# A Kronecker product in tiles of 32 rows: how a layer's first two products are laid on TensorE

## The chip, the cores and the metric

The kernel is one program on one core of a Trainium2 chip. The metric is the device time of one execution in microseconds (us). The core's engines run side by side and wait for each other through semaphores: TensorE (PE) with its weight loads (PEld), VectorE (DVE), ScalarE (ACT), GpSimd (POOL) and SyncE (SP), which issues most transfers. Every engine executes its own list of instructions in order.

## The reference

Four layers run one after the other on 2048 tokens (64 sequences of 32 steps, 128 features), each a recurrent or gated part followed by a feed-forward part with routed experts. Only the feed-forward part of layer 1 matters here, a mixture of 64 experts whose weights are Kronecker products. Eight steps of one sequence make one row of 1024 numbers, so there are 256 rows, each read as a 32 x 32 matrix `xs`. A row takes the two best of the 64 experts:

```
logits = x_flat @ W_router.T
vals, idx = jax.lax.top_k(logits, 2)
probs = jax.nn.softmax(vals, axis=-1)
Ag, Bg = A[idx], B[idx]                      # per row and expert: 64x32 each
Y = jnp.einsum('nkoi,nij,nkpj->nkop', Ag, xs, Bg)
h = jnp.einsum('nkop,nk->nop', Y, probs) * scale + bias   # 64x64 per row
h = gelu(h)                                  # then the same again, 64x64 down to 32x32
```

## The kernel before

Layer 1's feed-forward part is a chain of blocks, each closed by a barrier of all engines: `ru` (router logits and the choice of two), `gu` (`kron_gather`: the chosen experts' A and B tables are fetched by one-hot matmuls into `GA` and `GB`), `up` (`kron_up`, lines 839 to 955, the first Kronecker product), `rd` and `gd` (the same routing and gathering for the second product) and `down` (`down_scan`, the second product and the start of layer 2).

`kron_up` works in 16 turns (`Turns.COUNT`, line 633) of 16 rows: four lanes `n` of 32 partitions, and four rows (`BPT`, index `b`) per lane. A turn `s` has these steps:

1. POOL spreads the rows of turn `s` with a mask (`xm`, line 870).
2. PE brings them into the form 32 x 32 per lane and row (`px`, line 890): 16 matmuls of 128 rows to 32 columns.
3. DVE copies `px` four times side by side under a mask, so that a block-diagonal 128 x 128 matrix per `b` stands in `xd` (line 924).
4. PE multiplies each `xd` with the A tables of both experts (`pv`, line 897): four matmuls of 128 rows and 128 columns, mostly by zeros.
5. DVE weighs `pv` with the probabilities into `vd` (line 933), 1024 wide: each half of the 128 partitions serves two lanes, and `prob` has a second index that puts zeros where the other lane stands.
6. ACT copies this turn's part of `GB` into `gb` (line 948).
7. PE writes the bias into the accumulator `ph` with two bf16 matmuls of 512 columns (lines 907 and 908, high and low part of the bias), and adds `gb` times `vd` with 16 matmuls of 64 rows, 64 columns and 128 moving columns (line 913).
8. ACT applies GELU from `ph` into `H` (line 953).

Within step `s` of its list PE does `px` of turn `s`, `pv` of turn `s-1` and `ph` of turn `s-2`; the buffers are doubled, and `freed` (line 652) waits until the turn two before has been used up. `Turns.run` (line 638) writes out the first four steps and the last two and runs the ones between in a hardware loop of two steps a pass; since the turn's number is then in a register, `GA`, `GB` and `prob` are addressed with `bass.ds`. The blocks `gu` and `down` are written out without a loop.

Every matmul of 32-bit floats stands in the trace as two weight loads and two matmul records, every bf16 matmul as one of each.

Before `up`, at the end of `gu`, DVE scales the probabilities (line 772) and masks them twice (line 775). During `gu`, POOL splits the bias into bf16 parts (`split_bias`, lines 1256 to 1264).

Of the kernel before, what the change touches and what calls it, by code (L numbers as in the profile page):

```python
# [20 lines left out]
P = 128  # L21
# [601 lines left out]
E64 = 64  # L623
# [62 lines left out]
def kron_route(nc, tag, mats, d, K, hotT, prob, probs_dram, cls, scale, turn):  # L686
# [93 lines left out]
def kron_gather(nc, tag, K, tabs, hotT, dst, cls, beside, turn, on_pool=None):  # L780
# [6 lines left out]
    with Memory(nc, tag) as m:  # L787
# [6 lines left out]
        @block.sync  # L794
        def _(sp):
            spread(sp)

        if on_pool is not None:
            @block.gpsimd
            def _(pool):  # L800
                on_pool(pool)
# [37 lines left out]
def kron_up(nc, K, bias, x, bias_down, rows, GA, GB, prob, H, fetch, space):  # L839
# [5 lines left out]
    with Memory(nc, "up") as m:  # L845
        xm = space[:, 0, :].rearrange("p (j b o) -> p j b o", j=2, b=BPT)
        xd = space[:, 1, :].rearrange("p (j b o) -> p j b o", j=2, b=BPT)
        vd = space[:, 2:4, :].rearrange("p j (b k o) -> p j b k o", b=BPT, k=2)
# [4 lines left out]
        s_fetch, s_xm, s_px, s_xd, s_pv, s_vd, s_ph, s_h, s_gb = (  # L853
            m.sem(k) for k in ("fetch", "xm", "px", "xd", "pv", "vd", "ph", "h", "gb"))
# [27 lines left out]
        def _(pe):  # L882
            def step(s, j):
# [9 lines left out]
                if live(v):  # L893
                    pe.wait_ge(s_xd, v + 1)
                    freed(pe, s_vd, v)
                    for b in range(BPT):
                        last = nc.tensor.matmul(pv[:, i, b * P:(b + 1) * P], xd[:, i, b, :],
                                                GA[:, bass.ds(v * W + 2 * b, 2), :].rearrange("p k o -> p (k o)"),
                                                start=True, stop=True)
                    last.then_inc(s_pv, 1)  # L900
                v = s - 2
                if live(v):
                    pe.wait_ge(s_vd, v + 1)
                    pe.wait_ge(s_gb, v + 1)
                    freed(pe, s_h, v)
                    high, low = (piece.rearrange("p (o c) -> p o c", o=1) for piece in (bias[:, 0:E64], bias[0:E64, E64:P]))
# [12 lines left out]
        def _(dve):  # L919
            def step(s, j):  # L920
                if live(s):
                    dve.wait_ge(s_px, s + 1)
                    freed(dve, s_pv, s)
                    nc.vector.tensor_tensor(
                        xd[:, j, :, :].rearrange("p b (n j) -> p b n j", n=4),
                        px[:, j, 0:32 * BPT].rearrange("p (b o j) -> p b o j", b=BPT, o=1).to_broadcast([P, BPT, 4, 32]),
                        K["mn"].rearrange("p (o n j) -> p o n j", o=1, n=4).to_broadcast([P, BPT, 4, 32]),
                        ALU.mult).then_inc(s_xd, 1)
                v, i = s - 1, (j + 1) % 2
                if live(v):  # L930
# [3 lines left out]
                        vd[:, i, :, :, :].rearrange("p b k (m o) -> p (b k) m o", m=2),  # L934
                        pv[:, i, :].rearrange("p (w m o) -> p w m o", w=W, m=1).to_broadcast([P, W, 2, E64]),
                        prob[:, bass.ds(v * W, W), :].rearrange("p k (m o) -> p k m o", o=1).to_broadcast([P, W, 2, E64]),
                        ALU.mult).then_inc(s_vd, 1)
            turns.run(dve, step)

        @block.scalar  # L940
        def _(act):
            nc.scalar.activation(warm[:], K["ident"][:, 0:1], ACT.Gelu)

            def step(s, j):
                v, i = s - 1, (j + 1) % 2
                if live(v):
                    freed(act, s_ph, v)
                    nc.scalar.copy(gb[:, i, :, :].rearrange("p b c -> p (b c)"),
                                   GB[:, bass.ds(v * W, W), :].rearrange("p c o -> p (c o)")).then_inc(s_gb, 1)
                v = s - 2  # L950
                if live(v):
                    act.wait_ge(s_ph, v + 1)
                    nc.scalar.activation(H[:, :, bass.ds(v * W, W)].rearrange("p o w -> p w o"),  # L953
                                         ph[:, j, :].rearrange("p (w o) -> p w o", w=W), ACT.Gelu).then_inc(s_h, 1)
# [238 lines left out]
def kron_moe(nc, x, h, hid, d, S, scratch, tables, table_space, by_slot):  # L1193
    with Memory(nc, "kron") as m:
        cst = m.sb("cst", [P, 5 * P + 34])
        K = {"ident": S["ident"], "zero": S["zero"], "dve_chain": S["dve_chain"], "pr": m.sb("pr", [P, 2, 2]), "pb": m.sb("pb", [P, 4 * BLK]),
             "identb": m.sb("identb", [P, P], BF16), "twice": m.sb("twice", [P, P], BF16)}
# [828 lines left out]
```

## Time and profile before

| | |
|---|---|
| time, median of 3 runs | 819.53 us (817.35 to 821.59) |
| the profiled execution | 819.31 us, span 817.2 us |
| PE busy | 707.7 us, 87% of the span |
| PEld / DVE / ACT / POOL busy | 523.0 / 452.1 / 365.7 / 273.0 us |
| mean granted TensorE clock | 0.933 |
| block `gu` | 328.0 to 358.4 us |
| block `up`, first `px` to last GELU | 360.25 to 427.46 us |
| block `down` starts | 466.7 us |

The span is that of the instructions; the profiled execution's own time is 2.1 us longer. A row of the timeline gives the start, the duration from the first to the last of a run of like instructions, engine, line, operation, the tile written and those read, the shape, the count, and in brackets the engine's idle time just before with what ended it. "Issue" means that the engine waited for nothing that the profile shows. The granted clock is a share of 2.4 GHz.

### The profile page before, as it was taken

Reading aid. Unit: us, or ns where it says so; the run is one execution under the profiler, and the core shown is the slowest. Engines: PE = TensorE matmul, PEld = TensorE weight load, DVE = VectorE, ACT = ScalarE, POOL = GpSimd, SP = SyncE. Lnnn points to the kernel's source line nnn. Section 1 sums busy time; section 2 is a strip of 40 time slices with the busy share of each in tenths; the row PEclk is TensorE's granted clock in tenths of the full one; section 3 lists DMA queues with packets and bytes.
Section 4 is the critical chain, followed back from the end, with each engine's and each line's share of the span. In section 5 each row is a group of like instructions: output and inputs, shape, how many; then the busy total and the mean of one; then the engine's idle time right before and its main releaser. Section 6 shows DMA issues by size and latency. Waiting matters only on the chain. (4 is left out here: it accounts for less than half of the span.)

```text
span 817.2 us, 19347 instructions
## 1 busy us (share of the span) xinstructions
PE 707.7 (87%) x7937; PEld 523.0 (64%) x7937; DVE 452.1 (55%) x939; ACT 365.7 (45%) x683; POOL 273.0 (33%) x396
## 2 busy tenths in 40 slices
PE   4999799999999973569997789989689958999988
PEld 2566477777777743558877777736268746656544
DVE  3566768878976734554432735873023324465664
ACT  2667677876877711533330703561024311223232
POOL 5889609686940000033320143422720060000000
PEclk9999999999999975879998999978879978799999
DMA  6450062131000001020000020007321020403225
GB/s 215 110 159 1 1 188 73 53 103 53 1 0 1 1 1 32 8 106 2 0 1 2 18 78 4 4 1 280 116 61 39 26 55 8 104 26 79 81 57 122
DMA packets 28687, 46.42 MB, mean 57 GB/s; under 512 B 4321, under 2 KB 15585, under 8 KB 27969
## 3 DMA queue, kind: packets, MB, share of 16 engines
q1 hardware_dynamic: 27584, 43.22, 18.6%
q0 software_dynamic: 1024, 2.10, 0.9%
q8 instruction: 57, 0.93, 0.5%
q14 instruction: 22, 0.17, 0.1%
HBM read 40.06 MB, written 5.25 MB: 55 GB/s over the span
## 5 line engine op out<-in xcount | busy, mean ns | idle before, releaser
L544 DVE TENSOR_TENSOR front_hlo<-front_a,front_hhi 128x512 fp32r<-128x512 f32 x144 | 113.5, 790 | 52.7 <-ACT front_hhi L451 50.8
L444 ACT ACTIVATE front_a<-front_up,front_b 128x512 f32<-128x512 f32 x144 | 99.0, 688 | 34.3 <-PE front_up L296 24.8
L451 ACT CAST front_hhi<-front_a 128x512 fp32r<-128x512 f32 x144 | 88.0, 611 | 0.0
L294 PE MATMUL front_y<-front_hhi,front_whi 128*128 128x512 f32 x144 | 59.5, 413 | 8.0 <-DVE front_hlo L544 8.0
L294 PE MATMUL front_up<-front_thi,front_whi 128*128 128x512 f32 x144 | 63.5, 441 | 2.1 <-DVE front_tlo L499 2.1
L295 PE MATMUL front_up<-front_tlo,front_whi 128*128 128x512 f32 x144 | 58.2, 404 | 0.0
L296 PE MATMUL front_up<-front_thi,front_wlo 128*128 128x512 f32 x144 | 58.1, 403 | 0.0
L296 PE MATMUL front_y<-front_hhi,front_wlo 128*128 128x512 f32 x144 | 57.4, 399 | 0.0
L295 PE MATMUL front_y<-front_hlo,front_whi 128*128 128x512 f32 x144 | 57.3, 398 | 0.0
L1011 POOL TENSOR_TENSOR down_hs<-kron_H,zero 128x512 f32<-128x512 f32 x16 | 21.1, 1324 | 77.8 <-POOLq L62 52.4
L1687 PE MATMUL back_y<-back_hb,sorted_ew 128*128 128x512 f32 x80 | 41.6, 605 | 2.3 <-DVE back_hb L1870 2.3
L294 PEld LDWEIGHTS front_y<-front_hhi,front_whi 128*128 128x128 f32 x144 | 27.3, 189 | 21.6 <-DVE front_hlo L544 15.4
L870 POOL TENSOR_TENSOR tables_space<-kron_rows,kron_cst 128x512 f32<-128x512 f32 x16 | 20.3, 1274 | 59.8 <-PE up_px L890 31.1
L953 ACT ACTIVATE kron_H<-up_ph 128x512 f32 (+1 forms) x16 | 17.1, 1069 | 43.0 <-PE up_ph L913 43.0
L1590 POOL DMA_INDIRECT back_rows<-from_slot,sorted_pos x16 | 15.2, 948 | 61.4 <-DMA from_slot<-sorted_yT 56.8
L1482 ACT ACTIVATE e_a<-e_glu 128x352 f32<-128x352 f32 x23 | 10.7, 464 | 53.2 <-PE e_glu L1417 53.2
L1417 PE MATMUL e_glu<-sorted_w,e_hsT 128*128 x92 | 33.6, 493 | 1.0 <-DVE e_hsT L1496 1.0
L294 PEld LDWEIGHTS front_up<-front_thi,front_whi 128*128 128x128 f32 x144 | 27.6, 192 | 9.8 <-DVE front_tlo L499 2.2
L913 PE MATMUL up_ph<-tables_space,up_gb 64*64 64x128 f32 x512 | 32.2, 274 | 0.0
L1721 ACT ACTIVATE back_zr<-back_rec 128x128 f32<-128x128 f32 x32 | 8.9, 278 | 51.9 <-PE back_rec L1620 51.9
L296 PEld LDWEIGHTS front_up<-front_thi,front_wlo 128*128 128x128 f32 x144 | 27.8, 193 | 6.8
L296 PEld LDWEIGHTS front_y<-front_hhi,front_wlo 128*128 128x128 f32 x144 | 27.3, 190 | 6.6
(325 smaller groups left out, 1634.7 us busy)
## 6 DMA issues: line engine op xcount, KB each, us to landing
front_gate<-gate_rows SPq DMA_DIRECT2D x8, 1024.0 KB, 15.0
back_gate<-gate_rows SPq DMA_DIRECT2D x8, 1024.0 KB, 11.9
front_raw<-in_e_w SPq DMA_DIRECT2D x9, 512.0 KB, 4.4
sorted_w<-in_e_wp SPq DMA_DIRECT2D x8, 544.0 KB, 8.0
front_raw<-in_k_tab SPq DMA_DIRECT2D x4, 1024.0 KB, 4.8
kdn_wdown<-in_k_wdown SPq DMA_DIRECT2D x1, 2048.0 KB, 8.5
by_slot<-down_blank SPq DMA_DIRECT2D x1, 1472.0 KB, 7.6
from_slot<-sorted_yT SPq DMA_DIRECT2D x5, 256.0 KB, 2.3
```

The source lines that it names most:

```text
L294: nc.tensor.matmul(out, left[0], right[0], start=start, stop=False)
L295: nc.tensor.matmul(out, left[0], right[1], start=False, stop=False)
L296: return nc.tensor.matmul(out, left[1], right[0], start=False, stop=stop)
L444: nc.scalar.activation(a[:, u % 3, :], up[:, u % 3, :], ACT.Gelu_apprx_tanh, bias=b1[:, u % UNITS:u % UNITS + 1]).then_inc(s_act, 1)
L451: nc.scalar.copy(hhi[:, u % 3, :], a[:, u % 3, :]).then_inc(s_hi, 1)
L544: tt(hlo[:, u % 3, :], a[:, u % 3, :], hhi[:, u % 3, :].bitcast(F32), ALU.subtract).then_inc(s_lo, 1)
L870: nc.gpsimd.tensor_tensor(xm[:, j, :, :].rearrange("p b (n q t) -> p (b n) q t", n=4, q=4), rows[:, bass.ds(s * 32 * BPT, 32 * BPT)].rearr ...
L913: last = nc.tensor.matmul(ph[half, j, b * P:(b + 1) * P], gb[half, j, b, k * E64:(k + 1) * E64], vd[half, j, b, k, :], start=False, stop=( ...
L953: nc.scalar.activation(H[:, :, bass.ds(v * W, W)].rearrange("p o w -> p w o"), ph[:, j, :].rearrange("p (w o) -> p w o", w=W), ACT.Gelu).t ...
L1011: nc.gpsimd.tensor_tensor(hs[:, s % 2, :, :], H[:, :, at:at + 2 * BPT].rearrange("p o w -> p w o"), K["zero"][:].rearrange("p (w o) -> p w ...
L1417: last = nc.tensor.matmul(glu[:, j % 2, part, 0:F], hsT[:, j, :], weight(e, part * F, F), start=True, stop=True)
L1687: nc.tensor.matmul(y[:, k % 2, :], EW[:, col:col + P], hb[:, w % 3, :], start=i == 1, stop=i == PER_TILE - 1).then_inc(s_down, 1)
```

## The change

The first Kronecker product works in tiles of 32 rows. `xd` holds one 32 x 32 matrix per lane and row and no zeros; ACT makes it by a plain copy of 128 columns. `pv` is made by 16 matmuls of 32 rows, 32 columns and 128 moving columns in place of four full ones. `vd` is half as wide, and `prob` has no second index. `ph` takes 32 matmuls of 32 rows, 64 columns and 64 moving columns in place of 16; the two lanes of a half write the same partitions in two different banks, so `ph` has four banks. The weights are read from `GB` in place, so ACT's copy `gb` goes. The two bias matmuls, POOL's split of the bias and the bf16 constants go; DVE adds the bias while it takes `ph` into `sums`, and GELU reads `sums`. PE's list of the block is written out, with no loop; the other engines keep theirs.

```diff
-        link(nc.vector.tensor_scalar(pb[:, 0:NBK] if cls == 4 else prob[:], pb[:, 0:NBK], scale[:], None, ALU.mult))
-        if cls == 4:
-            for q in range(2):
-                link(nc.vector.tensor_scalar(prob[:, :, q], pb[:, 0:NBK], K["half4"][:, q:q + 1], None, ALU.mult))
+        link(nc.vector.tensor_scalar(prob[:], pb[:, 0:NBK], scale[:], None, ALU.mult))
...
-        gb = m.sb("gb", [P, 2, BPT, P])
+        sums = m.sb("sums", [P, 2, BANK])
-        ph = m.ps("ph", [P, 2, BANK])
+        ph = m.ps("ph", [P, 2, 2, BANK])
...
                     for b in range(BPT):
-                        last = nc.tensor.matmul(pv[:, i, b * P:(b + 1) * P], xd[:, i, b, :],
-                                                GA[:, bass.ds(v * W + 2 * b, 2), :].rearrange("p k o -> p (k o)"),
-                                                start=True, stop=True)
+                        for n in range(4):
+                            row = slice(32 * n, 32 * (n + 1))
+                            last = nc.tensor.matmul(pv[row, i, b * P:(b + 1) * P], xd[row, i, b, :],
+                                                    GA[row, v * W + 2 * b:v * W + 2 * b + 2, :].rearrange("p k o -> p (k o)"),
+                                                    start=True, stop=True)
...
-                    nc.tensor.matmul(ph[:, j, :], K["twice"][:], high.to_broadcast([P, 2 * BPT, E64]), start=True, stop=False)
-                    nc.tensor.matmul(ph[:, j, :], K["twice"][0:E64, :], low.to_broadcast([E64, 2 * BPT, E64]), start=False, stop=False)
                     for b in range(BPT):
-                        for q in range(2):
-                            half = slice(E64 * q, E64 * (q + 1))
-                            for k in range(2):
-                                last = nc.tensor.matmul(ph[half, j, b * P:(b + 1) * P], gb[half, j, b, k * E64:(k + 1) * E64],
-                                                        vd[half, j, b, k, :], start=False, stop=(b, k) == (BPT - 1, 1))
+                        for k in range(2):
+                            for n in range(4):
+                                row, half = slice(32 * n, 32 * (n + 1)), slice(E64 * (n // 2), E64 * (n // 2 + 1))
+                                last = nc.tensor.matmul(ph[half, j, n % 2, b * E64:(b + 1) * E64], GB[row, v * W + 2 * b + k, :],
+                                                        vd[row, j, b, k, :], start=k == 0, stop=k == 1, skip_group_check=True)
-            turns.run(pe, step)
+
+            for s in range(Turns.COUNT + 2):
+                step(s, s % 2)
...
+                    nc.vector.tensor_tensor(
+                        sums[:, j, :].rearrange("p (b m o) -> p m b o", m=2, o=E64),
+                        ph[:, j, :, 0:E64 * BPT].rearrange("p m (b o) -> p m b o", o=E64),
+                        bias[:].rearrange("p (m b o) -> p m b o", m=1, b=1).to_broadcast([P, 2, BPT, E64]), ALU.add).then_inc(s_sum, 1)
...
+                    nc.scalar.copy(xd[:, j, :, :].rearrange("p b o -> p (b o)"), px[:, j, 0:32 * BPT]).then_inc(s_xd, 1)
```

On PE, one pass of the loop before (its first half, one step of the list) reads as follows. The line of dots stands for three more pairs of an address instruction (ISA) and a `pv` matmul; `up_ph`, `up_pv` and `up_px` are the accumulators of the steps above.

```order
L655 REGISTER_ALU [waits up_xm]
L890 MATMUL up_px<-kron_cst,tables_space 32x32 [waits up_xd]
L890 MATMUL up_px<-kron_cst,tables_space 32x32 x15
L655 REGISTER_ALU [waits up_xd]
L897 ISA [waits up_vd]
L897 MATMUL up_pv<-kron_GA,tables_space 128x128
...
L655 REGISTER_ALU [waits up_gb,up_vd]
L907 MATMUL up_ph<-kron_bias_parts,kron_twice 128x512 [waits up_h]
L908 MATMUL up_ph<-kron_bias_parts,kron_twice 128x512
L913 MATMUL up_ph<-tables_space,up_gb 64x128 x16
```

The same step of PE's list in the changed kernel, of which 14 now stand in a row, without a loop:

```order
L882 MATMUL up_px<-kron_cst,tables_space 32x32 [waits up_xd,up_xm]
L882 MATMUL up_px<-kron_cst,tables_space 32x32 x15
L891 MATMUL up_pv<-kron_GA,tables_space 32x128 [waits up_vd,up_xd]
L891 MATMUL up_pv<-kron_GA,tables_space 32x128 x15
L903 MATMUL up_ph<-tables_space,kron_GB 64x64 [waits up_sum,up_vd]
L903 MATMUL up_ph<-tables_space,kron_GB 64x64 x31
```

A step has 64 matmuls of 32-bit floats where it had 36 and two of bf16, and `ph` waits for DVE's `sum` of two turns before in place of ACT's GELU. On DVE, in the loop of the same block (`up_sums` is the new tile, `tables_space` holds `xd` and `vd`):

```order
-L924 TENSOR_TENSOR tables_space<-up_px,kron_cst 128x512
+L917 ISA
+L917 TENSOR_TENSOR tables_space<-up_pv,kron_prob 128x512
 L655 REGISTER_ALU
-L933 ISA
-L933 TENSOR_TENSOR tables_space<-up_pv,kron_prob 128x1024
...
+L926 TENSOR_TENSOR up_sums<-up_ph,kron_bias_up 128x2x4x64
```

DVE's work on `px` has left its list, that on `pv` is half as wide, and the sum over `ph` has come behind it. On ACT, in the loop of the same block:

```order
-L948 ISA
-L948 COPY up_gb<-kron_GB 128x512
-L953 ISA
-L953 ACTIVATE kron_H<-up_ph 128x8x64
...
+L940 COPY tables_space<-up_px 128x128
+L944 ISA
+L944 ACTIVATE kron_H<-up_sums 128x8x64
```

ACT's copy now stands between `px` and `pv`, and its GELU waits for DVE.

## Rows read from the trace of the kernel before

**Rows 1.** Busy time in a stretch of `up`: engines, granted clock, DMA share, GB/s
```profile
395.00:400.00 5.00, 5.00 (x98) 4.24 (x96) 2.33 (x3) 1.50 (x2) 1.28 (x1) 1.00 0.00 0
```
**Rows 2.** Timeline, one turn of the loop in `up`, all engines
```profile
392.48 0.46 PE L890 MATMUL up_px<-kron_cst,tables_space 128*32 128x32 f32 x32
...
392.87 1.16 PE L897 MATMUL up_pv<-kron_GA,tables_space 128*128 x8
393.01 0.69 DVE L924 TENSOR_TENSOR tables_space<-up_px,kron_cst 128x512 f32<-128x512 f32 x1 [1.48 <-PE up_px L890]
393.18 1.28 POOL L870 TENSOR_TENSOR tables_space<-kron_rows,kron_cst 128x512 f32<-128x512 f32 x1 [2.68 <-PE up_px L890]
...
393.86 0.38 PE L907 MATMUL up_ph<-kron_bias_parts,kron_twice 128*128 128x512 bf16 x1
...
394.18 1.23 DVE L933 TENSOR_TENSOR tables_space<-up_pv,kron_prob 128x1024 f32<-128x1024 f32 x1 [0.48 <-PE up_pv L897]
...
394.49 2.01 PE L913 MATMUL up_ph<-tables_space,up_gb 64*64 64x128 f32 x32
...
396.44 0.46 PE L890 MATMUL up_px<-kron_cst,tables_space 128*32 128x32 f32 x32
```
**Rows 3.** Timeline, the start of `up` and its end
```profile
357.79 0.61 DVE L775 TENSOR_SCALAR kron_prob<-kron_pb,kron_cst 128x128 f32<-128x128 f32 x2
...
360.25 0.66 PE L890 MATMUL up_px<-kron_cst,tables_space 128*32 128x32 f32 x32 [3.80 <-POOL tables_space L870]
...
368.74 0.46 PE L890 MATMUL up_px<-kron_cst,tables_space 128*32 128x32 f32 x32
...
420.18 1.16 PE L897 MATMUL up_pv<-kron_GA,tables_space 128*128 128x128 f32 x8
...
426.44 1.02 ACT L953 ACTIVATE kron_H<-up_ph 128x512 f32<-128x512 f32 x1 [1.55 <-PE up_ph L913]
```
**Rows 4.** What PE waited for over the whole span: total, times, longest
```profile
PE gu_out L811 <- issue: 9.9, 6, 2.0
```
**Rows 5.** Timeline of PE alone, block `gu`
```profile
335.99 1.97 PE L811 MATMUL gu_out<-kron_hotT,tables_space 128*32 128x128 bf16 x128 [1.96 <-issue]
339.72 1.97 PE L811 MATMUL gu_out<-kron_hotT,tables_space 128*32 128x128 bf16 x128 [1.76 <-issue]
343.18 1.97 PE L811 MATMUL gu_out<-kron_hotT,tables_space 128*32 128x128 bf16 x128 [1.48 <-issue]
347.18 1.97 PE L811 MATMUL gu_out<-kron_hotT,tables_space 128*32 128x128 bf16 x128 [2.03 <-issue]
...
354.64 1.81 PE L811 MATMUL gu_out<-kron_hotT,tables_space 128*32 128x128 bf16 x88 [0.65 <-issue]
```
**Rows 6.** Timeline of PE alone, a turn of block `down`
```profile
486.73 0.35 PE L1076 MATMUL down_py<-kron_GB,down_vs 64*32 64x32 f32 x15 [0.51 <-issue]
487.00 1.33 PE L1047 MATMUL down_pr<-down_pys,kron_cst 128*32 128x32 f32 x32
488.27 1.15 PE L1059 MATMUL down_pv<-kron_GA,down_hs 64*64 64x64 f32 x32
489.35 0.72 PE L1076 MATMUL down_py<-kron_GB,down_vs 64*32 64x32 f32 x48
490.56 0.35 PE L1076 MATMUL down_py<-kron_GB,down_vs 64*32 64x32 f32 x16 [0.49 <-issue]
```
**Rows 7.** DMA, 336 to 352 us: queue, packets, MB, share of engines
```profile
q8 instruction: 4, 0.07, 2.0%
```
**Rows 8.** DMA, 380 to 420 us, all queues
```profile
DMA packets 0, 0.00 MB, mean 0 GB/s; under 512 B 0, under 2 KB 0, under 8 KB 0
```
**Rows 9.** Timeline of `down`: a copy 128 wide, a weighing 512 wide
```profile
491.00 0.27 ACT L1183 COPY down_pys<-down_py 128x128 f32<-128x128 f32 x1 [3.59 <-PE down_py L1076]
...
493.30 0.69 DVE L1112 TENSOR_TENSOR down_vs<-down_pv,kron_prob 128x512 f32<-128x512 f32 x1 [0.71 <-PE down_pv L1059]
```
**Rows 10.** Busy time in a stretch of `gu`: columns as in Rows 1
```profile
340.00:346.00 6.00, 3.66 (x251) 3.37 (x240) 4.16 (x4) 3.87 (x4) 0.00 (x0) 1.00 0.03 5
```

More of the change, by code:

```diff
@@ L771, in scale_and_mask, with kron_gather @@
         dve.wait_ge(s_pb, 64 * turn + 16 * cls)
[L772 to L775 removed]
+        link(nc.vector.tensor_scalar(prob[:], pb[:, 0:NBK], scale[:], None, ALU.mult))
     return spread, scale_and_mask
[L780 removed]
+def kron_gather(nc, tag, K, tabs, hotT, dst, cls, beside, turn):
     w = P // cls
@@ L796, in _ @@
             spread(sp)
[L798 to L801, printed above, removed]
         @block.tensor
@@ L846, in kron_up @@
         xm = space[:, 0, :].rearrange("p (j b o) -> p j b o", j=2, b=BPT)
-        xd = space[:, 1, :].rearrange("p (j b o) -> p j b o", j=2, b=BPT)
-        vd = space[:, 2:4, :].rearrange("p j (b k o) -> p j b k o", b=BPT, k=2)
-        gb = m.sb("gb", [P, 2, BPT, P])
+        xd = space[:, 1, 0:64 * BPT].rearrange("p (j b o) -> p j b o", j=2, b=BPT)
+        vd = space[:, 2, :].rearrange("p (j b k o) -> p j b k o", j=2, b=BPT, k=2)
+        sums = m.sb("sums", [P, 2, BANK])
         warm = m.sb("warm", [P, 1])
         px, pv = m.ps("px", [P, 2, BANK]), m.ps("pv", [P, 2, BANK])
-        ph = m.ps("ph", [P, 2, BANK])
-        s_fetch, s_xm, s_px, s_xd, s_pv, s_vd, s_ph, s_h, s_gb = (
-            m.sem(k) for k in ("fetch", "xm", "px", "xd", "pv", "vd", "ph", "h", "gb"))
+        ph = m.ps("ph", [P, 2, 2, BANK])
+        s_fetch, s_xm, s_px, s_xd, s_pv, s_vd, s_ph, s_sum, s_h = (
+            m.sem(k) for k in ("fetch", "xm", "px", "xd", "pv", "vd", "ph", "sum", "h"))
         block = m.block()
@@ L944, in step @@
             def step(s, j):
[L945 to L949, printed above, removed]
+                if live(s):
+                    act.wait_ge(s_px, s + 1)
+                    freed(act, s_pv, s)
+                    nc.scalar.copy(xd[:, j, :, :].rearrange("p b o -> p (b o)"), px[:, j, 0:32 * BPT]).then_inc(s_xd, 1)
                 v = s - 2
                 if live(v):
-                    act.wait_ge(s_ph, v + 1)
+                    act.wait_ge(s_sum, v + 1)
                     nc.scalar.activation(H[:, :, bass.ds(v * W, W)].rearrange("p o w -> p w o"),
-                                         ph[:, j, :].rearrange("p (w o) -> p w o", w=W), ACT.Gelu).then_inc(s_h, 1)
+                                         sums[:, j, :].rearrange("p (w o) -> p w o", w=W), ACT.Gelu).then_inc(s_h, 1)
             turns.run(act, step)
@@ L1194, in kron_moe @@
     with Memory(nc, "kron") as m:
-        cst = m.sb("cst", [P, 5 * P + 34])
+        cst = m.sb("cst", [P, 3 * P + 32])
         K = {"ident": S["ident"], "zero": S["zero"], "dve_chain": S["dve_chain"], "pr": m.sb("pr", [P, 2, 2]), "pb": m.sb("pb", [P, 4 * BLK]),
-             "identb": m.sb("identb", [P, P], BF16), "twice": m.sb("twice", [P, P], BF16)}
+             "identb": m.sb("identb", [P, P], BF16)}
         at = 0
-        for k, n in (("mq", P), ("mn", P), ("foldn", P), ("iota", P), ("fold", 32),
-                     ("half4", 2), ("same", P)):
+        for k, n in (("mq", P), ("foldn", P), ("iota", P), ("fold", 32)):
             K[k] = cst[:, at:at + n]
@@ L1218, in kron_moe @@
             wup = q.sb("wup", [P, 8, E64])
-            def split(pool):
-                link = S["pool_chain"].on(pool)
-                link(nc.gpsimd.tensor_copy(K["twice"][:], K["same"]))
-                split_bias(nc, link, bias_up, bias_parts)
             kron_start(nc, K, S, h, rows, d,
@@ L1236, in kron_moe @@
             finish = kron_route(nc, "ru", mats_up, d, K, hotT, prob, scratch[0], 4, scale_up, 0)
-            kron_gather(nc, "gu", K, (0, 1), hotT, (GA, GB), 4, finish, 0, split)
+            kron_gather(nc, "gu", K, (0, 1), hotT, (GA, GB), 4, finish, 0)
         with Memory(nc, "kdn") as q:
             wdown = q.sb("wdown", [P, E64, E64])
-            kron_up(nc, K, bias_parts, x, bias_down, rows, GA, GB, prob, H, (wdown[:], d["k_wdown"]), table_space)
+            kron_up(nc, K, bias_up, x, bias_down, rows, GA, GB, prob, H, (wdown[:], d["k_wdown"]), table_space)
             def mats_down(pe, emit):
@@ L1995, in patterns @@
         p % 32 == c[:, :32],
-        p // 32 % 2 == c[:, :2],
-        p % 64 == c % 64,
     ]
```

34 lines of the change are left out of this document (9 added, 25 removed).

## The prediction

> **What bounds the kernel now.** Three views are read: the busy time by stretch to find the engine that bounds `up`, the timeline of one turn to price its steps, and the list of PE's waits with PE's timeline in the two blocks that are already written out without a loop, since the change writes out `up` in the same way.
>
> In `up` PE is busy 5.00 us of 5.00 at the full clock of 2.4 GHz, while DVE, ACT and POOL are under half [rows 1]. The turn shows nothing but PE steps that follow each other: from one `px` to the next 396.44 - 392.48 = 3.96 us, made of `px` 0.39, `pv` 0.99, the two bias matmuls 0.63 and `ph` 1.95, each from start to start [rows 2]. The DVE and POOL rows of the turn, and GELU's on ACT [rows 3], name PE as what they waited for. So each microsecond that PE's turn loses is a microsecond of the program, until something else is later.
>
> What is later is seen in `gu`. PE idles there 9.9 us, six times, for nothing that the profile shows [rows 4]: it does 128 matmuls in 1.97 us, stands still for 1.5 to 2.0 us, and goes on. From the first resumption to the last, five periods, it takes (354.64 - 335.99)/5 = 3.73 us for 128 bf16 matmuls, that is for 256 instructions with their weight loads [rows 5]. In the same stretch the instruction queue moves 0.07 MB in four packets in 16 us [rows 7]: one packet of 16 KB per period. `down` shows it again with other work. A turn there has 32 + 32 + 64 = 128 matmul records, so 256 instructions and a few waits, and it too halts once a turn, after 48 records of `py` where it was 49 a turn earlier (the remainders are 16 and 15): the halt moves by about two instructions a turn, as a block of 256 in a turn of about 258 would. The period is 490.56 - 486.73 = 3.83 us [rows 6]. In the loop of `up`, from 380 to 420 us, there is not a single DMA packet [rows 8]: PE runs from what it holds. I read this as a supply of 256 instructions per 3.73 to 3.83 us to PE, wherever its list is not a loop.
>
> The Trainium skill, "Runtime: NRT & Kernel Launch", section "Instruction fetch mechanics", says that instructions come in 16 KiB blocks of 256 and that the cost of crossing a block is mostly hidden. The block is what the trace shows; "hidden" is not, with 9.9 us of PE's idle time in `gu` [rows 4]. By that sentence the turn would be PE's own work alone, which is the first rival below.
>
> **The change part by part.** All sums stand against the profiled execution, 819.31 us (span 817.2), which is 0.2 us below the median 819.53.
>
> *PE's own turn.* `px` stays: 0.39 us [rows 2]. The bias goes: 0.63. `pv` becomes 32 records of 128 columns in four tiles that share neither rows nor columns. No row shows tiles of 32 rows, so bounds: with four side by side, as the four column tiles of `gu` (1.97 us for 128 matmuls, 15.4 ns for one pass of 128 columns [rows 5]), a record of two passes costs 31 ns and `pv` 0.99 us; with two side by side, as `ph` now (1.95/32 = 61 ns [rows 2]), 1.95. `ph` becomes 64 records of 64 columns. `down`'s `pv` has that width with two tiles side by side: (489.35 - 488.27)/32 = 34 ns [rows 6], so 2.16 us with two, 1.08 with four. The turn is 2.46 us at best, 4.53 at worst. I take 2.5 to 3.5: four for `pv`, whose tiles are as separate as those of `gu`, two to four for `ph`.
>
> *PE's supply.* The new step has 64 float matmuls, 128 records, so 256 instructions and about three separate waits: the same number as a turn of `down`. At 3.73 us for 256 this is later than PE's 2.5 to 3.5, and it is what I take for the turn: some 3.8 us against 3.96.
>
> *The whole block.* Before: the first `px` at 360.25, the last matmul done at 426.4, 66.15 us; the first three steps take 8.49 of it (360.25 to 368.74) [rows 3]. After: 16 x 256 + 48 = 4144 instructions. The first three steps (448 of them) run at the low clock as before and wait for each other; without bias matmuls I take 8.0. The remaining 3,690 are 14.4 blocks; 14 of them at 3.73 are 52.2, and the 0.4 left runs at PE's own pace, 1.2. Sum 61.4, a gain of 4.7. At 3.46, the shortest of the five periods in `gu`, 57.6; at 4.00, the longest, 65.2 [rows 5].
>
> *The end of the block.* After the last `ph` DVE's sum now stands before GELU. It is 512 wide from an accumulator with a broadcast operand, as `down`'s weighing, 0.69 us [rows 9]; with a hop about 0.8. No cover: the barrier waits. Loss 0.8 (0.7 to 1.3, if the two banks slow it to what the 1024-wide row costs [rows 2]). What the last part of the list waits for beyond that is PE's next block, whose first instructions come in while DVE and ACT finish.
>
> *DVE's masks at the end of `gu`.* Two instructions, 0.61 us, behind the last copy and before the barrier [rows 3]: gain 0.6.
>
> *At nothing.* DVE's turn falls from 0.69 + 1.23 to 2 x 0.69, ACT's is 0.27 [rows 9] + 1.02 [rows 3], POOL's stays at 1.28 [rows 2]: all under 3.7. ACT's order adds a wait: its copy for `px` of turn s is queued behind GELU of turn s-3, which waits for DVE's sum, which waits for `ph`. From the end of that `ph`: 0.69 + 1.02 + 0.27 and three hops, 2.5 us; PE asks for the copy one step and one `px` later, 3.8 + 0.39. Cover 1.7 us at the forecast's turn, 0.4 if PE ran at 2.46. POOL's split of the bias lay beside `gu`, where POOL has nothing else and nobody waits for it; the smaller constants land beside four others. The granted clock stays at 1.00 in `gu` with PE idle for over a third of the time [rows 10], so the new halts should not lower it.
>
> Sum: 819.3 - 4.7 - 0.6 + 0.8 = 814.8 us. With the periods 3.46 and 4.00: 811.0 to 818.6.
>
> **The rivals.**
>
> *The supply is hidden.* PE's queue is refilled ahead, and the turn is PE's own 2.46 to 3.54. 13 turns of it, 8.0 before and 3 to 5 after, give 43 to 59 us: 796 to 812, middle 804. For it: `gu` starts at 328.0 and runs until 334.0 (335.99 less 1.96 of idle time) without a halt [rows 5], so something is held ahead. Against it: every later block of 256 in `gu` and each turn of `down` halted. Chance 0.08. It is the Trainium skill's rule from the section named above.
>
> *Nothing gained.* The blocks come at the slow end of what `gu` shows, 4.0 us, and the first one late, since the 2 MB of `wdown`, issued as the block starts, are on their way, so that the head stays at 8.5: 8.5 + 56 + 1.2 = 65.7, with 0.8 - 0.6: 819. For it: two of the five periods were 4.0. Against it: the five together make 3.73, and the turn of `down` is 3.83 [rows 5, 6]. Chance 0.14.
>
> *Slower: tiles of 32 rows that share columns.* The lanes 0 and 1 (and 2 and 3) use the same 64 columns from different rows. If such tiles, and those of `pv`, overlap no more than two at a time, the turn is 4.53 us: 9 + 13 x 4.53 + 6.3 = 74.2, and the time 827.5; if those of `ph` take turns one by one (68 ns a record, 4.3 us), some 845. It decides from a turn of 3.96, that is from about 2.6 us or 40 ns a record in `ph`. For it: no row shows two tiles in the same columns at once. Against it: `gu` runs four tiles at once, and the two lanes write different banks. Chance 0.10. The Trainium skill, "TensorE: Matmul & The Clock Gate", Part 3, gives 3.07 times the speed for four row tiles of 512 columns, which speaks against this rival; no run here shows it yet.
>
> **How the numbers follow.** What a measurement of this kernel can tell from no change is 0.5%, 4.1 us: faster is under 815.4, slower over 823.6. The forecast has 0.68, with 811.0 to 818.6 as its own range; its middle lies just under the bound, so 0.42 of it is faster and 0.26 within. With 0.08 and a little of the second rival, faster is 0.52; with 0.12 of the second, same is 0.38; slower is 0.10. The range leaves out most of the first and the third rival: 807 to 821.
>
> **What would show it.** Right: in `up` PE halts once a turn for "issue", 0.3 to 1.3 us, at a place that moves by one or two records a turn; one packet of the instruction queue every 3.7 us from 365 to 420; the turn 3.7 to 3.9 us; the last `ph` ends about 61 us after the first `px`. The rows of `pv` and `ph` between two halts give PE's own pace. Wrong: turns of 2.5 to 3.5 us without halts (the first rival); PE busy throughout with turns over 3.96 us (the third); a `pv` that waits for ACT's copy, where I gave the new order on ACT no price.

## The result and the profile after

| | before | after |
|---|---|---|
| time, median of 7 runs each | 819.73 us (817.35 to 822.70) | 815.76 us (814.35 to 817.52) |
| ratio, 95% interval | | 0.995 (0.9929 to 0.9971) |
| the profiled execution | 819.31, span 817.2 | 817.35, span 815.0 |
| first `px` to first matmul of `rd` | 67.5 us | 62.7 us |
| mean turn of `up` | 3.96 us | 3.73 us |

The changed kernel is 4.0 us faster by the medians, 0.5%. The forecast was 814.8; the measured ratio lies on the very bound of 0.5% that the prediction set between faster and no change.

PE's timeline of the kernel after, block `up`: its start, three turns with their halts, its end (columns as in [rows 2]).

```profile
358.09 0.66 PE L882 MATMUL up_px<-kron_cst,tables_space 128*32 128x32 f32 x32 [3.16 <-POOL tables_space L862]
...
365.60 0.46 PE L882 MATMUL up_px<-kron_cst,tables_space 128*32 128x32 f32 x32
...
384.28 1.07 PE L891 MATMUL up_pv<-kron_GA,tables_space 32*32 32x128 f32 x31
386.52 0.29 PE L891 MATMUL up_pv<-kron_GA,tables_space 32*32 32x128 f32 x1 [1.17 <-issue]
386.74 1.16 PE L903 MATMUL up_ph<-tables_space,kron_GB 32*64 32x64 f32 x64
387.83 0.46 PE L882 MATMUL up_px<-kron_cst,tables_space 128*32 128x32 f32 x32
388.22 1.06 PE L891 MATMUL up_pv<-kron_GA,tables_space 32*32 32x128 f32 x29
390.32 0.41 PE L891 MATMUL up_pv<-kron_GA,tables_space 32*32 32x128 f32 x3 [1.04 <-issue]
390.65 1.16 PE L903 MATMUL up_ph<-tables_space,kron_GB 32*64 32x64 f32 x64
391.74 0.46 PE L882 MATMUL up_px<-kron_cst,tables_space 128*32 128x32 f32 x32
392.13 1.06 PE L891 MATMUL up_pv<-kron_GA,tables_space 32*32 32x128 f32 x28
393.82 0.41 PE L891 MATMUL up_pv<-kron_GA,tables_space 32*32 32x128 f32 x4 [0.63 <-issue]
...
410.36 0.46 PE L882 MATMUL up_px<-kron_cst,tables_space 128*32 128x32 f32 x32
...
416.79 1.85 PE L903 MATMUL up_ph<-tables_space,kron_GB 32*64 32x64 f32 x109 [0.77 <-issue]
420.78 3.53 PE L718 MATMUL rd_logits<-kron_H,kdn_wdown 64*64 64x128 f32 x34 [2.15 <-PEq L62]
```

Each of these three turns has one halt for "issue". Its place moves from behind 31 records of `pv` to 29 and 28, as the remainders 1, 3 and 4 confirm. From step 3 to step 15 the turn is (410.36 - 365.60)/12 = 3.73 us. Where no halt falls into a step, its pace is seen: `px` 391.74 to 392.13, 0.39 us; `ph` 390.65 to 391.74, 1.09; and for a whole `pv` the row below, 1.00. PE's own turn would be 2.48 us; the rest is waiting.

Over the whole block there are 14 such halts; one turn has none. The same view a little earlier, a turn whose halt fell into `ph`:

```profile
365.99 1.08 PE L891 MATMUL up_pv<-kron_GA,tables_space 32*32 32x128 f32 x32
366.99 0.34 PE L903 MATMUL up_ph<-tables_space,kron_GB 32*64 32x64 f32 x6
368.31 1.14 PE L903 MATMUL up_ph<-tables_space,kron_GB 32*64 32x64 f32 x58 [0.98 <-issue]
```

What PE waited for from 350 to 425 us in the kernel after (total, times, longest); before, `up` had no halt for issue:

```profile
PE up_pv L891 <- issue: 7.9, 8, 1.4
PE up_ph L903 <- issue: 5.0, 6, 1.2
```

The instruction queue in the same kernel, 380 to 420 us, where [rows 8] had no packet at all (packets, MB, share of the engines):

```profile
q8 instruction: 11, 0.18, 1.8%
```

Eleven packets of 16 KB in 40 us are one per 3.6 us. And the busy time in the stretch of [rows 1]: PE falls from 5.00 to 4.37 of 5 us, and no other engine is near its limit: POOL is the only one that rises, from 1.28 to 1.81 us, since two of its instructions fall into the stretch instead of one. PE is short of instructions, not of data.

```profile
395.00:400.00 5.00, 4.37 (x209) 3.51 (x198) 2.26 (x4) 1.45 (x3) 1.81 (x2) 1.00 0.01 3
```

The end of the block, all engines, as in [rows 3]: DVE's sum stands between the last `ph` and GELU.

```profile
418.68 0.69 DVE L926 TENSOR_TENSOR up_sums<-up_ph,kron_bias_up 128x512 f32<-128x512 f32 x1 [0.24 <-PE up_ph L903]
```

From the last matmul of `up` (416.79 + 1.85 = 418.64) to the next block it takes 2.14 us, before 1.37.

Not all of the lead reaches the end. `rd` starts 7.0 us earlier than before in these two profiles (1.1 of it from ahead of `ru`, which the change doesn't touch), `down` 3.9 us (its first matmul, 464.2 against 468.1), and the span is 2.2 us shorter. The next section but one comes back to that.

### The profile page after: what moved, and what is told of

The parts are those of the page before. It is cut to its first block and busy times, and to the rows that moved or that the text cites. A ratio compares the mean times of both kernels' runs of the same rounds, so it can differ in the third digit from the quotient of the medians.

```text
span 815.0 us, 20992 instructions
## 1 busy us (share of the span) xinstructions
PE 688.0 (84%) x8801; PEld 510.2 (63%) x8801; DVE 444.1 (54%) x937; ACT 361.4 (44%) x683; POOL 270.0 (33%) x389
## 5 line engine op out<-in xcount | busy, mean ns | idle before, releaser
L544 DVE TENSOR_TENSOR front_hlo<-front_a,front_hhi 128x512 fp32r<-128x512 f32 x144 | 115.2, 802 | 53.8 <-ACT front_hhi L451 52.3
L944 ACT ACTIVATE kron_H<-up_sums 128x512 f32 (+1 forms) x16 | 17.1, 1079 | 39.2 <-DVE up_sums L926 39.2
L295 PEld LDWEIGHTS front_up<-front_tlo,front_whi 128*128 128x128 f32 x144 | 28.0, 194 | 4.5
```

The costliest lines, as they stand in the source:

```text
L295: nc.tensor.matmul(out, left[0], right[1], start=False, stop=False)
L544: tt(hlo[:, u % 3, :], a[:, u % 3, :], hhi[:, u % 3, :].bitcast(F32), ALU.subtract).then_inc(s_lo, 1)
```

## The experiments

The theory: written-out PE instructions come at 256 per 3.73 us, and a turn takes the larger of that supply and PE's own work. The rivals: tiles of 32 rows are slow on PE in some way that shows as halts; or writing a list out costs time whatever it holds. Each ratio is against the kernel before, run on the same chip as the experiment.

### e1: the second product in whole tiles again

The change without its second part: DVE's mask is back, and `pv` is four matmuls of 128 x 128, so a turn has 104 records and 3 waits, 211 instructions.

```diff
-                        for n in range(4):
-                            row = slice(32 * n, 32 * (n + 1))
-                            last = nc.tensor.matmul(pv[row, i, b * P:(b + 1) * P], xd[row, i, b, :],
...
+                        last = nc.tensor.matmul(pv[:, i, b * P:(b + 1) * P], xd[:, i, b, :],
...
```

> The changed kernel with pv again in four full 128x128 matmuls on the masked xd that DVE makes (no 32-row tiles in pv); ph in 32-row tiles, bias on DVE and the written-out list stay. PE's own turn is the same by the trace (pv 0.99 us with 8 records before, 1.00 with 32 after), but a turn has 208 instructions and 3 waits in place of 256 and 3. Supply theory (256 instructions per 3.73 us bound the turn): turn 211/256 x 3.73 = 3.07 us in place of 3.8, the block about 51 us in place of 60.5, time about 807 us. Rival (the halts belong to the small tiles or to a dependency that the profile does not name, not to the number of instructions): the turn stays at 3.7 to 3.8, time 815 to 816; DVE's third instruction would only add.

Measured: 803.33 us (800.59 to 805.38), ratio 0.9804 (0.9772 to 0.9837). PE's timeline:

```profile
392.62 0.81 PE L901 MATMUL up_ph<-tables_space,kron_GB 32*64 32x64 f32 x40 [0.73 <-issue]
393.36 0.46 PE L882 MATMUL up_px<-kron_cst,tables_space 128*32 128x32 f32 x32
393.75 1.16 PE L889 MATMUL up_pv<-kron_GA,tables_space 128*128 128x128 f32 x8
394.83 0.92 PE L901 MATMUL up_ph<-tables_space,kron_GB 32*64 32x64 f32 x47
396.56 0.50 PE L901 MATMUL up_ph<-tables_space,kron_GB 32*64 32x64 f32 x17 [0.80 <-issue]
396.99 0.46 PE L882 MATMUL up_px<-kron_cst,tables_space 128*32 128x32 f32 x32
```

`pv` takes 394.83 - 393.75 = 1.08 us against the 1.00 of the 32-row tiles: leaving the zeros out saves PE 0.08 us a turn and asks for 48 instructions more. The halts are still there, 3.94 us apart here, but no longer in every turn, and the turn from step 3 (362.88) to step 14 (396.99) is 3.10 us on average. From the first `px` to the end of the last `ph` it takes 50.9 us, as forecast; the time is 3.7 us better than the forecast 807. So one part of the change, taken back, makes the rest worth four times as much (2.0% against 0.5%).

### e2: `px` twice

The changed kernel with every matmul of `px` issued twice into the same place, 323 instructions a turn.

```diff
-                            last = nc.tensor.matmul(px[row, j, b * 32:(b + 1) * 32], xm[:, j, b, row], K["fold"], start=True, stop=True)
+                            for _ in range(2):
+                                last = nc.tensor.matmul(px[row, j, b * 32:(b + 1) * 32], xm[:, j, b, row], K["fold"], start=True, stop=True)
```

> The changed kernel with each px matmul issued twice into the same place: 64 more instructions a turn and 0.39 us more work of PE, where PE idles 1.2 to 1.3 us a turn. Supply theory: a turn of 323 instructions takes 323/256 x 3.73 = 4.7 us in place of 3.8, the block grows by 13 to 15 us, time about 829 us; the DMA view shows the same packet every 3.73 us. Rival (the halts are not the supply): the 0.39 us fit into the idle time or add at most 16 x 0.39 = 6 us, 816 to 822.

Measured: 830.54 us (828.77 to 833.76), ratio 1.0149 (1.0115 to 1.0182). PE's timeline:

```profile
402.45 0.86 PE L883 MATMUL up_px<-kron_cst,tables_space 128*32 128x32 f32 x64
403.24 1.07 PE L892 MATMUL up_pv<-kron_GA,tables_space 32*32 32x128 f32 x32
404.25 0.67 PE L904 MATMUL up_ph<-tables_space,kron_GB 32*64 32x64 f32 x27
405.63 0.80 PE L904 MATMUL up_ph<-tables_space,kron_GB 32*64 32x64 f32 x37 [0.71 <-issue]
```

The doubled `px` costs PE 0.79 us instead of 0.39, and the turn grows from 3.73 to 4.74 us ((425.81 - 368.97)/12, from step 3's `px` to step 15's): 64 instructions cost 1.0 us, 0.4 us of which PE works. One of these turns ran for the most part at the 1.2 GHz level: behind a halt of 1.70 us that ended at 394.03 the granted clock was 0.71 from 394 to 398 us and 0.50 from 398 to 402.4, and the turn that starts at 396.71 took 5.74 us. The other eleven average 4.65 us.

### e3: the kernel before with PE's list written out

```diff
-            turns.run(pe, step)
+            for s in range(Turns.COUNT + 2):
+                step(s, s % 2)
```

> The kernel before with PE's list of the block written out and nothing else changed: this part of the change alone. Supply theory: a turn of about 151 instructions needs 2.2 us of supply, under PE's 3.96, so the turn stays at 3.96 and the time at 819 to 820; packets of the instruction queue appear in the block, one every 6.7 us, and nobody waits for them. Rival (a written-out list costs PE time by itself, through halts at block ends of 0.5 to 1 us each): about 9 halts, 824 to 828.

Measured: 823.36 us (821.38 to 824.01), ratio 1.0054 (1.0033 to 1.0074). PE's timeline in `up`, and the first halt in `down`:

```profile
390.85 0.46 PE L890 MATMUL up_px<-kron_cst,tables_space 128*32 128x32 f32 x32
...
394.81 0.46 PE L890 MATMUL up_px<-kron_cst,tables_space 128*32 128x32 f32 x32
...
478.49 1.04 PE L1048 MATMUL down_pr<-down_pys,kron_cst 128*32 128x32 f32 x23 [3.38 <-issue]
```

The turn is 394.81 - 390.85 = 3.96 us, that of the loop, without a halt: its 151 instructions are supplied in 2.2 us and hidden behind PE's work. Writing a list out costs nothing there, so in `up` a list costs by what it holds, against the second rival. The loss outside the forecast lies elsewhere: a halt of 3.38 us near the start of `down`, where before had 1.46. What stands there is the subject of e8.

### e11: the changed kernel with its list in a loop

All tiles of 32 rows stay. PE's list becomes a loop of two turns a pass again. DVE and ACT copy the turn's part of `GA` and `GB` into doubled buffers first, so that in the loop PE cuts its 32-row tiles from buffers with fixed places, and the waits for `pv` stand ahead of `px`.

```diff
-            for s in range(Turns.COUNT + 2):
-                step(s, s % 2)
+            turns.run(pe, step)
...
+                    nc.vector.tensor_copy(ga[:, j, :, :].rearrange("p w o -> p (w o)"),
+                                          GA[:, bass.ds(s * W, W), :].rearrange("p w o -> p (w o)")).then_inc(s_ga, 1)
...
+                    nc.scalar.copy(gb[:, i, :, :].rearrange("p b c -> p (b c)"),
+                                   GB[:, bass.ds(v * W, W), :].rearrange("p c o -> p (c o)")).then_inc(s_gb, 1)
```

> [...] The arithmetic is the changed kernel's. Supply theory: a pass of some 530 instructions is held, as that of 430 was, so the halts for issue end after the first two passes and the turn is PE's own 0.39 + 1.00 + 1.09 = 2.48 us and a small gap per pass, 2.5 to 2.8; first px to rd_logits 51 to 53 us against 62.7, about 805 us (802 to 808). Rival, tiles of 32 rows cost PE something that the halts hid: turn 3.2 us or more with PE busy, 810 to 815. Rival, a pass of 530 isn't held: turns of 3.7 us with a packet of the instruction queue every 3.7 us, 815 to 818.

Measured: 807.56 us (805.18 to 808.68), ratio 0.9854 (0.9808 to 0.9899). PE's timeline, a pass of two turns, and the instruction queue from 375 to 400 us:

```profile
389.66 0.46 PE L888 MATMUL up_px<-kron_cst,tables_space 128*32 128x32 f32 x32 [0.42 <-DVE tables_space L925]
390.05 1.07 PE L895 MATMUL up_pv<-up_ga,tables_space 32*32 32x128 f32 x32
391.05 1.16 PE L908 MATMUL up_ph<-tables_space,up_gb 32*64 32x64 f32 x64
392.14 0.46 PE L888 MATMUL up_px<-kron_cst,tables_space 128*32 128x32 f32 x32
...
395.15 0.46 PE L888 MATMUL up_px<-kron_cst,tables_space 128*32 128x32 f32 x32 [0.46 <-DVE tables_space L925]
```

```profile
q8 instruction: 1, 0.02, 0.3%
```

With matmuls of the same number and shapes (only their tables come from copies), and one packet where the written-out list needed seven, the first turn is 2.48 us, PE's own time to the hundredth; the second has a wait for DVE. The mean is (400.61 - 384.20)/6 = 2.74 us. From the first `px` to `rd` it takes 53.5 us, a little over the 51 to 53 expected: the list ahead of the loop and its first pass still halt, and behind their longest halt, 1.65 us, the granted clock was 0.58 from 366 to 370 us. This is the decisive run: against the rival that 32-row tiles are slow on PE, nothing is left but the number of their instructions.

### e5: fewer instructions still

As e1, with `px` in four matmuls of 128 columns instead of sixteen of 32: 163 instructions.

```diff
-                        for n in range(4):
-                            row = slice(32 * n, 32 * (n + 1))
-                            last = nc.tensor.matmul(px[row, j, b * 32:(b + 1) * 32], xm[:, j, b, row], K["fold"], start=True, stop=True)
+                        last = nc.tensor.matmul(px[:, j, b * 32:(b + 1) * 32], xm[:, j, b, :], K["fold"], start=True, stop=True)
```

> e1_full_pv with px in four matmuls of 128 columns in place of 16 of 32 (the same numbers: the four lanes are the columns of one load). A turn has 160 instructions and 3 waits: 2.4 us of supply. Supply theory: now PE's own turn bounds, px (0.4 to 1.0 us, no row shows it) + 0.99 + 1.09, so 2.5 to 3.1 us where e1_full_pv has 3.10, with no halt for issue in the middle of the block; time 794 to 804. Rival (the tiles, not the count, set the turn): no change against e1_full_pv, 803, or slower by the longer loads.

Measured: 810.43 us (805.74 to 811.08), ratio 0.9853 (0.9807 to 0.9899): 0.5% behind e1 by the ratios (whose intervals overlap), and a miss against 794 to 804. PE's timeline, and the busy time by stretch (columns as in [rows 1]):

```profile
380.63 1.08 PE L880 MATMUL up_px<-kron_cst,tables_space 128*128 128x32 f32 x8
381.54 1.14 PE L887 MATMUL up_pv<-kron_GA,tables_space 128*128 128x128 f32 x8
382.61 1.16 PE L899 MATMUL up_ph<-tables_space,kron_GB 32*64 32x64 f32 x64
383.70 1.08 PE L880 MATMUL up_px<-kron_cst,tables_space 128*128 128x32 f32 x8
```

```profile
366.00:374.00 8.00, 8.00 (x127) 7.43 (x129) 2.95 (x5) 1.07 (x1) 2.20 (x2) 0.50 0.00 0
374.00:382.00 8.00, 8.00 (x206) 7.55 (x201) 5.01 (x8) 2.63 (x3) 2.65 (x3) 1.00 0.02 4
```

The halts are gone, as the theory says, but two things took the gain. `px` now costs 0.91 us instead of 0.39: eight records whose loads are 128 columns wide and whose matmuls move 32. And the granted clock was 0.50, the level of 1.2 GHz, until 374 us, while e1 had 1.00 in the first of these stretches. PE is busy throughout, so the turn is its own work. At the full clock it is no longer than e1's, 3.07 against 3.10 us; what e5 loses it loses at the start: from the first `px` to that of step 4 it takes 374.48 - 358.42 = 16.06 us, e1 365.45 - 355.41 = 10.04.

### e6 and e7: e1 and e5 with the list in a loop

The edit is that of e11, without the copy of `GA` and with the waits where they were.

> e1_full_pv with PE's list of the block back in the hardware loop of two turns, and for that ACT's copy of GB into gb as before (0.64 us a turn on ACT); 32-row tiles in ph, bias on DVE. A pass of the loop has about 430 instructions. Supply theory, if a pass of that length is held as the loop before's 300 were: no supply at all in the loop, the turn is PE's own 2.5 us (or 2.7 with the address instructions), 13 x 0.5 = 6 us less than e1_full_pv, about 797. If the pass is too long to be held: blocks are fetched in every pass and the turn is 3.1 us or more, 803 to 820. Rival (halts belong to the tiles): turn 3.1, 803.

> e6_loop with px in four matmuls of 128 columns as in e5_full_pv_px: a pass of the loop has about 340 instructions, near the 300 that the loop before held without a packet. Supply theory: no packets of the instruction queue in the loop, turn 2.5 to 3.1 us set by PE itself, 795 to 804; if e6_loop fetched and this one doesn't, the length that is held lies between. Rival: as e1_full_pv, 803.

Measured: e6 803.43 us (801.09 to 804.22), ratio 0.9777 (0.9738 to 0.9816); e7 810.72 (807.67 to 815.04), 0.9863 (0.9817 to 0.9908). PE's timeline in e6:

```profile
374.19 0.22 PE L883 MATMUL up_px<-kron_cst,tables_space 128*32 128x32 f32 x1 [1.48 <-issue]
374.43 2.07 PE L890 MATMUL up_pv<-kron_GA,tables_space 128*128 x8
...
383.70 0.46 PE L883 MATMUL up_px<-kron_cst,tables_space 128*32 128x32 f32 x32
...
389.08 0.64 PE L883 MATMUL up_px<-kron_cst,tables_space 128*32 128x32 f32 x32 [0.17 <-issue]
```

The loop's turn is (389.08 - 383.70)/2 = 2.69 us against e1's 3.10. But the list ahead of the loop and its first pass are still supplied in blocks (the halt of 1.48 us), and right behind that halt `pv`'s row lasts 2.07 us, where it lasts 1.16 later: the granted clock was 0.57 from 374 to 378 us. From the first `px` to `rd` e6 takes 51.8 us, e1 53.0, so of the 6 us forecast 1.3 came, and the time came out as e1's (the two ratios' intervals overlap), a miss against 797. e7 started at the low clock like e5 and had its time, a miss against 795 to 804.

### e4 and e8: the bias alone, and what `down` takes back

e4 is the kernel before, loop and all, with one part of the change: DVE adds the bias, PE's two bias matmuls are gone. e8 adds one edit in `down`: SP writes the blank rows of `by_slot` in eight pieces, one a turn, instead of at once.

```diff
-            sp.dma_start(by_slot.rearrange("(j p) f -> p j f", p=P), blank[:].rearrange("p (o f) -> p o f", o=1)
-                         .to_broadcast([P, SLOT_TILES, P])).then_inc(s_zero, 16)
...
+            for i, lo in enumerate(cuts):
+                hi = min(lo + 3, SLOT_TILES)
+                sp.wait_ge(s_pv, 3 + i)
+                sp.dma_start(slots[:, lo:hi, :], blank[:].rearrange("p (o f) -> p o f", o=1)
+                             .to_broadcast([P, hi - lo, P])).then_inc(s_zero, 16)
```

> The kernel before with one part of the change alone: the two bias matmuls go, DVE adds the bias into sums, GELU reads sums, POOL's split goes; loop, full tiles, masks and ACT's copy stay. In the loop there is no supply limit, so PE's turn is 3.96 - 0.63 = 3.33 us and the gain 16 x 0.63 = 10 us, less 0.8 for DVE's step at the end: about 810.5 us, less than the whole change. Rival (DVE, now 0.69 + 1.23 + 0.69 = 2.6 us a turn, or ACT behind it, becomes late): turn 3.6 to 4, 815 to 820.

> e4_before_bias (bias on DVE alone, in the loop; its block up was 6.1 us shorter than before, and its block down lost 4 us in one halt of 4.14 us of PE) with one edit in block down: the blank write of 1.5 MB to by_slot goes out in eight pieces, one a turn, in place of at once. Theory: PE's halt is a block of its list that comes only after the transfer that was queued before it (in three traces the halt ends 10.2 to 10.6 us after the first matmul of down, when the transfer lands), so it shrinks to 1.5 us or less and the time falls by about 3 us, to 816 to 818. Rival (the halt comes from where the ends of the blocks fall and not from the transfer): unchanged, 820 to 821.

Measured: e4 820.56 us (815.80 to 821.65), ratio 1.0006 (0.9987 to 1.0025); e8 815.04 (811.36 to 820.15), 0.9937 (0.991 to 0.9965). The start of `down` in e4, PE's timeline, then the DMA view's row of the write (engine, count, size, us from issue to landing; SP issued it at 468.37):

```profile
476.15 1.40 PE L1054 MATMUL down_pr<-down_pys,kron_cst 128*32 128x32 f32 x32 [4.14 <-issue]
```

```profile
by_slot<-down_blank SPq DMA_DIRECT2D x1, 1472.0 KB, 8.1
```

e4 missed its forecast of 810.5 us by 10. Its `up` is 6.0 us shorter (first `px` to `rd`, 362.2 to 423.6), less than forecast: the turn is 3.56 us and not 3.33, mostly since `pv` takes 1.08 us where it took 0.99, and every other `pv` of the loop stands 0.16 to 0.20 us for issue. Then PE stands 4.14 us at the start of `down` until 476.15, close to where the write lands (468.37 + 8.1 = 476.5). The halt there was 2.02 us after the change, 2.55 in e1, 3.38 in e3. Nine of the ten kernels that write the rows at once have such a halt, 0.9 to 4.1 us long, and in all nine it ends 10.1 to 10.6 us after `down`'s first matmul. The kernel before is the tenth, and it differs; its halt and its write (issued at 470.6):

```profile
475.70 0.33 PE L1076 MATMUL down_py<-kron_GB,down_vs 64*32 64x32 f32 x11 [1.46 <-issue]
```

```profile
by_slot<-down_blank SPq DMA_DIRECT2D x1, 1472.0 KB, 7.6
```

Here the halt ends 7.6 us after `down`'s first matmul and 2.5 us before the write lands (478.2): a packet of the instruction queue came through in the middle of the write. With the write in pieces PE's timeline in e8 has, for the place of e4's halt, only this:

```profile
474.31 0.19 PE L1088 MATMUL down_py<-kron_GB,down_vs 64*32 64x32 f32 x1 [0.23 <-issue]
```

The longest halt of e8's `down` is 0.5 us, and by e8's ratio the bias alone, with the write in pieces, is worth what the whole change is. That the write makes e4's long halt is shown by e8. I read the rest so: a long write delays an instruction block that PE asks for meanwhile, mostly until the write is almost done, but not always, as the kernel before shows; how much this costs depends on where in the list the block ends, which any change to the length of `up`'s list shifts. That would be the loss of e3, too, which was not run with the pieces.

### e9 and e10: e1 and e6 with the write in pieces

> The e1 kernel (the second product in four 128x128 matmuls, 211 instructions a turn, the rest as changed) with the blank rows of by_slot written in pieces of three slot tiles, each once three turns' worth of work is done, so that no instruction block that is asked for in `down` stands behind the whole write. Supply theory with the queued write: `up` as in e1, turn 3.1 us, and the halt of 2.55 us near the start of `down` shrinks to about 0.5: about 801 us (799 to 803). Rival, the pieces only move the wait: e1's 803 again, with a halt of 2 us or more elsewhere in `down`.

> The e6 kernel (as e1, with PE's list for `up` back in a loop of two turns, so that blocks come only until the loop is held) with the blank rows of by_slot written in pieces. `up` as in e6, steady turn 2.7 us, after halts of 0.6 and 1.5 us in the first two passes; `down` without its long halt: about 801 us (798 to 803). Rival, that the loop's gain in `up` is lost again in `down` whatever the write: 803 to 804.

Measured: e9 802.77 us (799.63 to 803.47), ratio 0.9759 (0.9728 to 0.9790); e10 802.04 (800.82 to 803.34), 0.9760 (0.9731 to 0.9788). In e9 the halt at that place is 0.56 us; e10 has 0.84 us there and one of 1.16 us later. The intervals reach into those of e1 and e6, so the gain of the pieces is shown by e8 but not by these two. Both are 2.4% faster than the kernel before, the changed kernel 0.5%.

## Why the prediction was right

| kernel | instructions a turn | supply at 3.73 us per 256 | PE's own steps | turn measured |
|---|---|---|---|---|
| e3 | 151 | 2.20 | 3.96 | 3.96 |
| e5 | 163 | 2.37 | 0.91 + 1.07 + 1.09 = 3.07 | 3.07 |
| e1 | 211 | 3.07 | 0.39 + 1.08 + 1.09 = 2.56 | 3.10 |
| after | 259 | 3.77 | 0.39 + 1.00 + 1.09 = 2.48 | 3.73 |
| e2 | 323 | 4.71 | 0.79 + 1.01 + 1.09 = 2.89 | 4.74 |

*Supply.* In all five written-out lists the turn is the larger of the two columns, within 0.04 us. (PE's own steps in e3 and e5 are read from the same turns, so there the table says only that nothing was halted.) The instruction queue moved 3 packets in e3, 5 in e5, 6 in e1 and 7 in the changed kernel and e2 from 375 to 400 us, and one or two in the loops. That is the prediction's main step, drawn from `gu` and `down` alone [rows 5, 6]. The Trainium skill's sentence that the cost of crossing a block is mostly hidden ("Runtime: NRT & Kernel Launch", "Instruction fetch mechanics") holds for e3 and e5, where PE's own work is longer than the supply, and not for the changed kernel, where 12.9 us of halts stand in `up`. The same section says that kernels prefer full unrolling where possible, a taken branch being able to break the prefetch. Here the loop of e11 halted for issue only up to 379 us and then, until its last pass, not at all, while the unrolled list halted to the end.

*PE's own turn.* I took 2.5 to 3.5 us; it is 2.48. For `pv` four tiles side by side were right (0.99 forecast, 1.00 measured). For `ph` I allowed two to four, and it is four: 64 records in 1.09 us are 17 ns each, where two at a time would be 34 [rows 6]. Tiles that share columns run side by side, so the third rival, slower, is refuted. The Trainium skill's 3.07 times for four row tiles ("TensorE: Matmul & The Clock Gate", Part 3) points the same way.

*The block.* First `px` to the end of the last `ph`: 60.55 us, forecast 61.4. The first three steps took 7.51 (358.09 to 365.60) instead of 8.0, the rest 53.04 instead of 53.4. (The remaining instructions are 3,696, not 3,690, which changes nothing.) The tail cost 0.77, forecast 0.8. The masks gave 0.64, forecast 0.6: PE's wait for the first `px` fell from 3.80 [rows 3] to 3.16 us.

*At nothing.* ACT's new order made no wait for PE. The cover for DVE's weighing was thinner than I thought: once `ph` waited 0.87 us for it, in a turn without a halt. The granted clock, which I had held safe from the new halts because it stays at 1.00 in `gu`, was 1.00 from 366 to 418 us here, where no halt is longer than 1.4 us. That was luck, for the reading stopped too soon: [rows 10] end at 346 us, and in the same `gu` the clock was 0.76 from 350 to 354 us, behind two halts of 2.03 us, where 128 matmuls took 2.80 us in place of 1.97. In `up`, too, the clock fell to its 1.2 GHz level for a few microseconds behind halts of 1.48 (e6), 1.65 (e11) and 1.70 us (e2), though not behind another of 1.74 in e2.

*The sum.* From these terms the gain is 66.15 - 60.55 + 0.64 - 0.77 = 5.5 us, forecast 4.5. The medians show 4.0 and the two profiled spans 2.2. That 814.8 came within 1.0 us of the median 815.76 is thus in part luck: the block's gain was forecast 0.9 us too small, and about 1.5 us of cost behind the block were not in the sum at all. What takes the difference lies there, in work that the change doesn't touch. The first 5 us of `rd`, the kernel after:

```profile
420.80:425.80 5.00, 5.00 (x62) 5.00 (x64) 0.00 (x0) 0.00 (x0) 0.00 (x0) 0.66 0.01 3
```

and the kernel before, the same view:

```profile
427.80:432.80 5.00, 5.00 (x92) 5.00 (x94) 0.00 (x0) 0.00 (x0) 0.00 (x0) 1.00 0.02 3
```

PE did 62 records at a mean granted clock of 0.66 where before did 92 at 1.00: 30/92 x 5 = 1.6 us. In all, `rd` and `gd` took 43.4 us (420.8 to 464.2) against 40.3. At the start of `gd` the clock was lower, too: 0.69 from 442.6 to 452.0 us, against 0.83 from 448 to 457 before. PE stood still for 2.15 us just ahead of `rd`, 1.37 before, so the tail may have a second price, that of the clock. Of the eleven kernels with 2.1 to 2.2 us there, seven had 0.66 to 0.71 in the next 5 us (the changed one, e4, e6, e7, e8, e10, e11) and four 1.00 (e1, e2, e5, e9); the two with 1.37 us, before and e3, had 1.00. What decides it stays open. `down` gave 1.0 us back, and the layers behind it, whose code is the same, took 2.7 us more in this execution than in that of before; in their first 10 us the granted clock was 0.50 to 0.55 against 0.66, and the rest was not followed.

Of the rivals, "supply hidden" and "slower" are refuted by runs; "nothing gained" (819) is refuted by the interval, and by the block, which took 60.55 us where that rival needs 65.7. Between "faster" (0.52) and "same" (0.38) a result on the bound decides nothing.

## What to carry to other kernels

Count instructions as you count columns. When a list is written out, a turn takes the larger of PE's work and its instructions' supply (3.73 us per 256 here), and smaller tiles, which need more instructions, pay only while the supply is ahead, and then only what PE saves: 0.86 us a turn in `ph` (1.95 to 1.09), but 0.08 at most in `pv`. In this kernel taking `pv`'s tiles back (e1) or putting the list into a loop (e11) gave another 1.5% and 1.0%, more than the 0.5% of the change as it stands. Read the halts for "issue" in a block that is already written out before writing out another, and look for a long write that is queued just where the next instruction block is asked for.

## What the runs showed that I had not expected

- An instruction block that PE asks for during a write of 1472 KB can come late: halts of 0.9 to 4.1 us in ten kernels. With the write in pieces of 192 KB the longest in `down` is 0.5 us in e8, 0.7 in e9 and 1.2 in e10.
- With the granted clock at 0.50 PE was busy 8.00 of 8.00 us in e5 (366 to 374), and still the clock rose only at about 374 us, 16 us after the first `px`; in e1 the mean from 358 to 366 us was 0.90, 3 to 11 us after its first `px`. e7 did as e5. Whether the wider `px` does that was not tested; e5 and e7 share it, and no other kernel has it.
